# Adjacency passes of a two-layer graph kernel: eight result buffers, next patterns ahead of results, and the residual rows' store and load merged into their neighbouring stages

### Which function is being tuned?

```python
# layer 0, h = relu(layernorm(x)), S = adj + I
Rf = S / S.sum(axis=1, keepdims=True)
Rb = S / S.sum(axis=0)[:, None]
Xf, Xb, Xa = h, h, h
Z = 0
for s in range(2):
    A = adj_from_feats(Xa, W1, W2, W3)     # nucleus (p = 0.9) attention over 4096 columns
    Xf, Xb, Xa = Rf @ Xf, Rb @ Xb, A @ Xa
    Z = Z + (Xf @ U1[s] + Xb @ U2[s] + Xa @ U3[s])
x = x + layernorm(h + Z) * gamma + beta
# layer 1, h = relu(layernorm(x))
A = (adj != 0)
x = x + (A @ (h @ W + b)) / A.sum(axis=0)[:, None]
```

### What does the change do?

In `stream`, the number of result buffers and of their semaphores goes from 2 to 8 (`TPG`). The vector engine's program is regrouped: of each following group it does the first four patterns before it reads the results of the group that ends. In the first `mix`, the sync queue stores Z in four quarters, each issued behind the stores of the same quarter of the split rows, and all twelve stores are waited for at the end. The load of Z is issued behind the second load of the weights and waited for together with it. `move` is gone.

```diff
-def load_weights(nc, mem, a, name):
+def load_weights(nc, mem, a, name, z=None):
...
-            sp.wait_ge(weights_in, 10 * 16)
+            if z is not None:
+                sp.dma_start(mem.Z[:], z.rearrange("(t p) d -> p t d", p=P)).then_inc(weights_in, 16)
+            sp.wait_ge(weights_in, (10 if z is None else 11) * 16)
...
-        res = [sb(f"res{s}", [P, W]) for s in range(2)]
+        res = [sb(f"res{s}", [P, W]) for s in range(TPG)]
...
-                    sp.dma_start(dst[TPG * g + a], res[a % 2][:]).then_inc(res_out[a % 2], 16)
+                    sp.dma_start(dst[TPG * g + a], res[a][:]).then_inc(res_out[a], 16)
...
-            with dve.Fori(0, NIG) as g:
-                if kind != "fb":
-                    with dve.Fori(0, RG) as r:
-                        for s in range(SLOTS):
...
+            def patterns(n):
+                for s in range(SLOTS):
+                    dve.wait_ge(tile_in[s], 16 * n + 16)
+                    if kind == "x":
+                        dve.tensor_scalar(pat[s][:], raw[s][:], 0.0, None, ALU.not_equal, ALU.add,
+                                          accum_out=mem.degree[:, bass.ds(SLOTS * n + s, 1)]
+                                          ).then_inc(pat_ready, 1)
+                    else:
+
+                        dve.wait_ge(tile_used, SLOTS * n + s + 1)
+                        dve.tensor_scalar(pat[s][:], raw[s][:], 0.0, None,
+                                          ALU.not_equal).then_inc(pat_ready, 1)
+
+            def results(g):
                 for a in range(TPG):
...
-                    dve.wait_ge(res_out[a % 2], 16 * (TPG // 2 * g + a // 2) + 16)
+                    dve.wait_ge(res_out[a], 16 * g + 16)
...
+            patterns(0)
+            with dve.Fori(0, NIG - 1) as g:
+                with dve.Fori(1, RG) as r:
+                    patterns(RG * g + r)
+                patterns(RG * g + RG)
+                results(g)
+            with dve.Fori(1, RG) as r:
+                patterns(RG * (NIG - 1) + r)
+            results(NIG - 1)
...
-                    sp.wait_ge(split_out, 8 * 16)
+
+                        sp.wait_ge(product_read, (m + 1) * NT // 4 + 2)
+                        sp.dma_start(mem.z_d.rearrange("(t p) d -> p t d", p=P)[:, tiles],
+                                     mem.Z[:, tiles]).then_inc(split_out, 16)
+                    sp.wait_ge(split_out, 12 * 16)
...
-            move(nc, mem, "zo", mem.z_d, mem.Z, True)
...
-        load_weights(nc, mem, a, "w1")
-        move(nc, mem, "zi", mem.z_d, mem.Z, False)
+        load_weights(nc, mem, a, "w1", mem.z_d)
...
-def move(nc, mem, name, dram, tile, out):
-
-    with ExitStack() as c:
-        moved = c.enter_context(nc.semaphore(name + "_moved"))
-        block = c.enter_context(nc.Block())
-
-        @block.sync
-        def _(sp):
-            rows = dram.rearrange("(t p) d -> p t d", p=P)
-            sp.dma_start(rows if out else tile[:], tile[:] if out else rows).then_inc(moved, 16)
-            sp.wait_ge(moved, 16)
```

More of the change, by code:

```diff
@@ L1089, in stream @@
         acc_read = sem("acc_read")
-        res_out = [sem(f"res_out{s}") for s in range(2)]
+        res_out = [sem(f"res_out{s}") for s in range(TPG)]
         block = c.enter_context(nc.Block())
@@ L1118, in store @@
                     sp.wait_ge(acc_read, TPG * g + a + 1 + TPG)
-                    sp.dma_start(dst[TPG * g + a], res[a % 2][:]).then_inc(res_out[a % 2], 16)
-            for s in range(2):
-                sp.nop().then_inc(res_out[s], 16)
+                    sp.dma_start(dst[TPG * g + a], res[a][:]).then_inc(res_out[a], 16)
+            for a in range(TPG):
+                sp.nop().then_inc(res_out[a], 16)
             if kind == "x":
@@ L1142, in _ @@
             store(NIG - 1)
-            for s in range(2):
-                sp.wait_ge(res_out[s], 16 * (NT // 2 + 1))
+            for a in range(TPG):
+                sp.wait_ge(res_out[a], 16 * (NIG + 1))
         if split:
@@ L1240, in _ @@
                         dve.tensor_copy(mem.rowsum[:, bass.ds(t, 1)], ps[a][:, D:D + 1])
-                    dve.wait_ge(res_out[a % 2], 16 * (TPG // 2 * g + a // 2) + 16)
+                    dve.wait_ge(res_out[a], 16 * g + 16)
                     if kind == "x":
[L1244 to L1249, removed]
+                        dve.tensor_tensor(res[a][:], ps[a][:, 0:D], mem.Z[:, t, :], ALU.add).then_inc(acc_read, 1)
                     else:
-                        dve.scalar_tensor_tensor(res[a % 2][:], ps[a][:, 0:D], mem.rdeg[:, bass.ds(t, 1)],
+                        dve.scalar_tensor_tensor(res[a][:], ps[a][:, 0:D], mem.rdeg[:, bass.ds(t, 1)],
                                                  mem.Z[:, t, :], ALU.mult, ALU.add).then_inc(acc_read, 1)
+            patterns(0)
[7 more added lines that the diff above has]
+            results(NIG - 1)
 def values(nc, mem):
```

### What does the profiler show before the change?

How to read it: one execution, slowest core, us unless ns; L and a number is a source line. 1 busy time by engine, 2 the same in 40 slices (tenths; PEclk the granted TensorE clock), 3 DMA queues, 4 the chain that set the end, 5 groups by cost and what they waited for, 6 DMA issues and landing times. The chain is left out here.

```text
span 4199.9 us, 59355 instructions
## 1 busy us (share of the span) xinstructions
PE 3120.4 (74%) x17028; PEld 2204.8 (52%) x17028; DVE 2962.7 (71%) x7586; ACT 1844.4 (44%) x1771; POOL 299.0 (7%) x167
## 2 busy tenths in 40 slices
PE   0999852777778777757399939759998988691888
PEld 0888730546556556514255525435555555571677
DVE  3444537888888888278888888988888883257533
ACT  2344416668677677144245524425455442202100
POOL 0777200000000000000000000000000000002000
PEclk9999986889888888979699979979999999895999
DMA  4999450000000000134144424424444443431576
GB/s 140 370 382 383 181 166 0 5 4 4 4 6 4 4 6 6 43 98 147 48 146 150 147 71 133 133 88 148 150 140 137 143 144 103 131 93 40 183 266 230
DMA packets 357040, 501.93 MB, mean 120 GB/s; under 512 B 28800, under 2 KB 229824, under 8 KB 356800
## 3 DMA queue, kind: packets, MB, share of 16 engines
q1 hardware_dynamic: 347584, 487.06, 34.9%
q10 hardware_dynamic: 9216, 12.59, 0.8%
HBM read 390.48 MB, written 109.05 MB: 119 GB/s over the span
## 5 line engine op out<-in xcount | busy, mean ns | idle before, releaser
L55 PE MATMUL a_ps_o<-VF,a_WT 128*128 128x256 f32 x4096 | 927.1, 381 | 0.0
L55 PEld LDWEIGHTS a_ps_o<-VF,a_WT 128*128 128x128 f32 x4096 | 778.4, 191 | 121.3
L55 PE MATMUL a_ps_s<-a_ring 128*128 128x512 f16 x3072 | 735.0, 380 | 40.0 <-DMA a_ring<-fbs_d 33.1
L519 ACT ACTIVATE a_WT<-a_ps_t 128x512 f32<-128x512 f32 x512 | 295.2, 596 | 1051.6 <-PE a_ps_t L410 1048.7
L55 PE MATMUL a_ps_l<-KH,QS 128*128 128x512 f16 x512 | 244.9, 478 | 584.5 <-DVE a_E L574 574.2
L55 PEld LDWEIGHTS a_ps_s<-a_ring 128*128 128x128 f16 x3072 | 291.8, 98 | 363.8 <-DMA a_ring<-fbs_d 64.3
L632 DVE SCALAR_TENSOR_TENSOR a_work<-a_E,a_point 128x4096 f32<-128x4096 f32 x96 | 430.1, 4480 | 39.3 <-issue 35.1
L55 PEld LDWEIGHTS a_ps_l<-KH,QS 128*128 (+1 forms) x512 | 57.7, 113 | 727.6 <-DVE a_E L574 649.6
L55 PE MATMUL sx_ps<-V,sx_hl 128*128 (+2 forms) x3072 | 348.7, 276 | 106.3 <-POOL sx_hl L1169 96.1
L410 PE MATMUL a_ps_t<-ident,a_factor 128*128 128x128 f32 x2048 | 319.9, 294 | 84.3 <-ACT a_WT L519 59.6
L55 PEld LDWEIGHTS sx_ps<-V,sx_hl 128*128 128x128 f16 x3072 | 299.7, 98 | 155.2 <-issue 97.4
(11 more groups left out here) (247 smaller groups left out, 3644.8 us busy)
## 6 DMA issues: line engine op xcount, KB each, us to landing
a_ring<-fbs_d SPq DMA_DIRECT2D x544, 256.0 KB, 3.1
sx_raw<-adj_t_in SPq DMA_DIRECT2D x128, 512.0 KB, 5.8
hl_d<-sx_hl SPq DMA_DIRECT2D x128, 512.0 KB, 5.0
a_ring<-hl_d SPq DMA_DIRECT2D x512, 128.0 KB, 2.8
sh_raw<-adj_t_in SPq DMA_DIRECT2D x128, 512.0 KB, 4.4
VF<-rows_d SPq DMA_DIRECT2D x16, 512.0 KB, 7.4
fb_d<-a_second ACTq DMA_DIRECT2D x32, 256.0 KB, 2.0
mfb_rows<-fb_d SPq DMA_DIRECT2D x32, 256.0 KB, 2.6
```

The costliest lines, as they stand in the source:

```text
L55: return nc.tensor.matmul(out, lhsT, rhs, start=start, stop=stop, skip_group_check=True)
L519: act.activation(WT[:, m % HC], ps_t[:, m % TS], ACT.Copy).then_inc(wT_copied, 1)
```

### How fast was the old version?

| | us |
|---|---|
| the profiled execution's own time | 4201.66 |
| its span in the profile | 4199.9 |
| first pass over adj ("sx"), first load issued to last store issued | 91.5 to 467.1 |
| sx: vector engine waits for a result store, 12 times | 18.4 |
| first `mix`: last write of Z; store of Z issued; next stage's first load issued | 548.5; 561.5; 575.4 |
| second weight load: first issued; load of Z issued; next stage's first load issued | 3599.7; 3610.1; 3623.6 |
| last pass ("sh"), first matmul to the last result store issued | 3929.2 to 4197.2 |
| sh: vector engine waits for a result store, 22 times | 19.8 |
| sh: tensor engine waits for the first pattern of a group, 4 times | 32.4 |

### What happened to the run time?

Run time went down by 1.1%.

The changed kernel took 4158.3 us, the median of four executions (4154.1 to 4158.9); the kernel before took 4203.1 us (four executions, 4201.9 to 4205.6). The ratio is 0.9891, with a 95% interval of 0.9873 to 0.9908: 44.8 us less, where 35.5 us less was forecast. The profiled execution has a span of 4156.1 us against 4199.9, that is 43.8 us less, at a mean granted clock of 0.896 against 0.893.

The account below looks back on a forecast made before the run. It took three places outside attention to set the end, each stage waiting for the one before; savings of 15 + 3.5 + 11 + 2.5 + 3.5 = 35.5 us gave 4166.5, predicted as 4167 us, range 4155 to 4181.

Parts of the forecast that it names:

- Last pass: Last pass over adj: 15 us saved at three group boundaries and 3.5 us at the end by back-to-back bank reads.
- the 15 forecast: Last pass, three group boundaries: about 3.8 us lost at each where 9 were, some 5 saved each.
- First pass: First pass over adj: next patterns fit in 7.28 us of vector idle; 3 us at three boundaries, about 2 at end.
- milder loss: First pass: results wait for the fourth load's landing, which would eat its 9 us; no chance of its own given.
- the 9 us of the boundaries: First pass: the load behind the stores issued at about 191 instead of 194.01, 3 us at each of three boundaries.
- Z stored in quarters and loaded with the weights: Store of Z loses one landing and one stage change, 2.5 us; its load starts about 5 us earlier, worth 3.5.
- strongest rival: Last pass: shorter pauses cut the tensor clock from 0.9 to 0.7, adding 66 us, about 4232 us; chance of slower 0.02.

### Why was the prediction right in the sum and wrong in its parts?

The forecast was 4167 us, in a range of 4155 to 4181; 4158.3 was measured. The direction and the range held. The gain was under-forecast by 9 us, and that is the sum of several misses of both signs. "Before" and "after" below are one profiled execution of each kernel, 43.8 us apart.

**Main cause, as forecast.** Two result buffers made the vector engine wait for a store between the bank reads of each group (18.4 us in the first pass over adj and 19.8 in the last); eight take that away. With eight buffers, the merged transfers of Z and the old order of the vector engine's work (results of a group first, patterns of the next group behind them), the kernel took 4148.8 us against 4200.8, and its two passes were 43.8 us shorter than before (362.7 and 248.4 us for 379.9 and 275.0). The full change, with the next four patterns ahead of the results, made them 31.7 us shorter (372.7 and 250.5). The buffers account for the whole gain of the passes; the new order gave part of it back.

**Last pass: 18.5 us forecast, 24.5 measured; a term was missing.** The forecast set 3.8 us lost while the banks are read against the tensor engine's pause of 8.98 us: 5 us saved at each of three boundaries between groups, and 3.5 at the end. Measured were 19.7 us at the three boundaries and 4.8 at the end. What it didn't count is the clock: behind the pause of 8.98 us the engine was granted 0.50 for 3.5 us, then 0.84 for 2.9 us. When 72 matmuls of no use filled that pause in the kernel before, the clock stayed at 1.00 and the pass became 7.7 us shorter. After the change the pause is 1.18 us and the clock stays at 1.00, so this comes on top. The rest, an estimate of 12.0 us (19.7 less 7.7), is less than the 15 forecast. The reads were quicker than forecast: 3.22 us for eight where about 4 were taken (two of 0.48 us each took 0.88, so one starts 0.40 behind the other, and eight take 3.3). But some tiles into each next group the tensor engine waits again, 1.67 us in the first case and 5.3 us over the pass, for loads issued behind the stores, which the forecast didn't have.

**First pass: 11 us forecast, 7.2 measured; the step that failed.** The forecast said that the next four patterns fit into the 7.28 us in which the vector engine is idle ahead of the results, so that the load behind the stores would come 3 us earlier at each boundary. It judged the room by the engine's idle time and not by when the four loads land. In the changed kernel the fourth pattern began only at 187.37, when its load was there, so the reads began at 188.51 (183.19 before), the tensor engine paused 2.86 us for them, as long in all as it had paused at this boundary before, and the load behind the stores was 0.6 us earlier, with the later start of the pass allowed for (1.4 and 1.3 us more at the next two). The forecast named this as a milder loss, which would eat the 9 us of the boundaries, and gave it no weight in its sum. It is what happened in the main: 3.4 of the 9 us came (366.8 us before, 363.4 after, from the first load to the first filled result buffer of the last group), and 3.8 us at the end, where 2 were forecast. With the old order and eight buffers the reads began at 184.26 and the pass took 362.7 us, 10 us less than with the new order.

**Z stored in quarters and loaded with the weights: 6 us forecast, 2.0 measured.** The store was argued rightly as limited by bandwidth (333 GB/s from the first quarter's issue to the end of the stage, after the change); 1.3 us of the 2.5 came. The load was given 3.5 us for an earlier start, although the stretch in which weights and Z are loaded (3599.7 to 3623.6) moved 269 GB/s already; issued earlier, its transfer took 17.8 us from issue to landing and not 13.1, with 305 GB/s and the DMA engines busy throughout, and 0.7 us remained. With these moves alone the two stages were 1.8 and 1.0 us shorter. The argument from bandwidth should have been used for both.

**Attention: nothing forecast, 12.1 us measured.** Nothing in attention was changed. Its second stage was 1868.7 to 1872.0 us in the four kernels with the old first pass and no padding, and 1861.4 and 1861.5 us in the two with the new one (1864.5 with eight buffers and the old order, another length of the program again). Writing 52 tiny columns ahead of it, about as many instructions as the new first pass adds to the vector engine's program, in a kernel otherwise as before, brought it to 1857.2 us. So it is the place of its instructions in the program, not the first pass's work, that matters: pauses in which the vector engine waits for nothing that the profile shows, up to 2.9 us each at two instructions of the search and 24.0 us together, fall away. In the kernel with only the transfers of Z moved they stand at two other instructions (17.2 and 6.4 us), and the stage is as long as before. The Trainium skill, page "Runtime: NRT & Kernel Launch", section "Instruction fetch mechanics", states that engines stream their program in blocks and that a taken branch to code outside what is held must fetch it first. The moved pauses agree with this; that the borders of such blocks are what decides was not shown, since no trace shows a fetch and only one length of padding was tried. This gain says nothing of the change: the padding also made first attention 4.0 and the later mixing stages 5.8 us longer, and only 4.4 us were left of it in the time.

**The other side.** The forecast's strongest rival was that the tensor engine would be granted less clock with shorter pauses. It did not happen: the mean clock of the last pass rose from 0.92 to 0.98. The rival had the sign of that effect wrong, and the sum left the effect out.

Without attention the stages gained 31.7 us (43.8 - 12.1) where 35.5 were forecast. The range would have held without attention's 12.1 us too, but that the sum came so near is partly luck: 6.0 us too little for the last pass stand against 3.8 too much for the first and 4.0 too much for Z.

### What carries over to other kernels?

When a pause of the tensor engine goes, price the slow matmuls behind it as well as the pause. Before work of the next round is put ahead of the results of this one, look at when its inputs land: a consumer that frees banks and queues must not stand behind a load. And split a measured gain by stages before believing it, since a stage that wasn't touched can move by 10 us when code ahead of it grows.

### What did the runs show of the hardware that was not expected?

- Position of code: 52 more vector instructions ahead made an unchanged stage 14.8 us shorter (1872.0 to 1857.2 us) and another 5.8 us longer (301.3 to 307.1 us).
- Whether the clock falls behind a short pause is not fixed. In the kernel with eight buffers and the old order, pauses of 2.77, 2.73 and 2.72 us stand ahead of three groups; the clock in the first 2.7 to 3.7 us behind them was 0.68, 1.00 and 0.61. After the full change, with 1.18 us of pause and matmuls paced by the bank reads, it was 1.00. So the new order did buy the clock in the last pass, and still lost by 2.1 us.
